# The first item's row maxima from a base and a rectified key difference, in a hybrid block on one core

## The chip, the cores and the metric

One core of a Trainium2 chip (trn2) runs the whole kernel as one program. The metric is the device time in microseconds (us) of one execution. Engines: PE is TensorE, DVE is VectorE, ACT is ScalarE, POOL is GpSimd, SP is SyncE, which here only issues transfers.

## The reference, cut to what matters

`x` is (2, 1024, 128) float32. Four sublayers with residuals follow one another:

```python
x = x + attn_a(layernorm(x))     # gated mixing with convolutions
x = x + ffn(layernorm(x))        # ternary weights, relu squared, 128 -> 512 -> 128
x = x + attn_b(layernorm(x))     # below
x = x + ffn(layernorm(x))

# attn_b: 16 heads of 8
qkv = x @ qkv_w.T + qkv_b
scores = einsum('hbds,hbdt->hbst', q, k) / sqrt(8)
w = softmax(scores, axis=-1)
attn = einsum('hbst,hbdt->hbsd', w, v)
return attn @ out_w.T + out_b
```

The softmax is taken over 1024 keys, so each of the 2 x 16 x 1024 query rows needs its largest score before its exponentials are formed. For one row the largest of all 1024 scores is max over t in 0..511 of max(q.k0[t], q.k1[t]), where k0 and k1 are the keys of the two halves of the sequence, and max(a, b) = a + relu(b - a).

## The kernel before, in words

Everything up to the second sublayer (the first ffn) is a pipeline over four chunks of 512 tokens. `take_tokens` (DVE) adds the ffn's result to `x`, `stats` and `norm` form the next normalisation, `turn_h` (PE) transposes a chunk, `turn_copy` (ACT) takes it out of PSUM into `hT`. From `hT` come q and k of a chunk (`qk(c, lo, hi)` on PE, two matmul products, one for q and one for k) and v (`v(c)`). `first_parts` (ACT) and `qk_out` (DVE, chunks 0 and 1) or `second_part` (POOL, chunks 2 and 3) split q and k into two float32r parts. SP then stores the parts to `q_scr` and `k_scr` in DRAM (`store_parts`) and loads them back in another layout (`load_k`, `load_q`, `load_quad`) into `qt[r]` and `kt[r]`, which hold four heads ("quad") with both parts side by side on the partitions.

The attention works in 16 items of four heads by 512 queries (`NI = 16`; item `hn` is quad `n = hn // 2`, half `hn % 2`). Each item has 16 units (`HT`): 128 queries of one head against 1024 keys. A unit is two matmuls of 62 rows by 512 columns into a pair of PSUM banks (`max_mm(u, 0)`, `max_mm(u, 1)`), and one `tensor_reduce` of DVE over the 1024 columns (`unit_max`) that writes one column of `mx`. Once the 16 units of an item are done, PE turns `mx` (`turn_max`), ACT takes its negative twice (`negate`), POOL forms the remainder (`split_shift`) and SP writes both into two rows of `qt` (`load_shift`), so that the score matmul of the exponentials subtracts the row maximum.

The loop over items on PE waits for that (`shift_in`). Its step `s` does two units of later row maxima (22 units ahead of the exponentials: `HT + LEAD`), four score matmuls (`exp_mm`) for ACT's exponentials, and the product with v of the step before (`pv`). The 22 units ahead of the loop are written out by hand among the last turns and projections: units 0 to 13 one by one, with `v(1)` to `v(3)`, `qk(2)`, `qk(3)` and `turn_h` between them, then units 14 to 21 in pairs, with three groups of matmuls that compute nothing needed (`keep_busy`). `m_banks` says which banks a unit uses, `m_free` which unit must have been read before. `E_TURN_MAX` and `E_EXP` number the uses of the banks of the exponentials.

Of the kernel before, what the change touches and what calls it, by code (L numbers as in the profile page):

```python
# [52 lines left out]
SCALE = float(HD) ** -0.5  # L53
NI = 2 * NQ
NR = 3
NPB = 4
# [7 lines left out]
MBANKS = ((4, 5), (6, 7))  # L64
EARLY_MBANKS = ((4, 5), (2, 3))
LEAD_MBANKS = ((6, 7), (0, 1), (2, 3), (4, 5), (6, 7), (2, 3), (4, 5), (6, 7))
HT = QH * TC
NU = NI * HT
LEAD = 6
PAIRED = 14  # L70
SPARE_BANKS = {HT: 2, HT + 2: 1, HT + 4: 1}
LEAD_READ = {HT: PAIRED, HT + 2: HT, HT + 4: HT}
TURN_FIRST_AT = HT + 2
TURN_MAX_STEP, TURN_MAX_AFTER = BT - LEAD // 2, 2
# [67 lines left out]

def e_bank(slot):
    if slot < E_LATE:
        return EBANKS[slot % len(EBANKS)]
    at = (slot - E_LATE) % (len(EBANKS) + len(LATE_EBANKS))
    return EBANKS[(E_LATE + at) % len(EBANKS)] if at < len(EBANKS) else LATE_EBANKS[at - len(EBANKS)]


def m_banks(slot):  # L150
    if slot < PAIRED:
        return EARLY_MBANKS[slot % 2]
    return LEAD_MBANKS[slot - PAIRED] if slot < HT + LEAD else MBANKS[slot % 2]

# [6 lines left out]
def build(nc, ins, out):  # L161
# [3 lines left out]
    with ctx:  # L165
# [3 lines left out]
        def sem(name):  # L169
# [74 lines left out]
        qt = [sb(f"qt{r}", [P, 2, RJ, CH], F32R) for r in range(NBUF)]  # L244
        kt = [sb(f"kt{r}", [P, RJ, 2, CH], F32R) for r in range(NBUF)]
        v4 = [val_f[:, r * BT * QH * VB:(r + 1) * BT * QH * VB].rearrange("p (t j w) -> p t j w", t=BT, j=QH)
              for r in range(NV)]
# [3 lines left out]
        pexp = [gate[:, 0, :, :], gate[:, 1, :, :], acc[:, 0, :, :], acc[:, 1, :, :]]  # L251
# [3 lines left out]
        attn = sb("attn", [P, NQ, HD, QH * BT])  # L255

        relu = gate_f[:, 0:NR * CH].rearrange("p (i c) -> p i c", i=NR)
# [61 lines left out]
        m_mm, m_read, shift_high, shift_split = sem("m_mm"), sem("m_read"), sem("shift_high"), sem("shift_split")  # L319
        attn_flat = sem("attn_flat")  # L320
        ao_biased, stored = sem("ao_biased"), sem("stored")

# [12 lines left out]
        def _(sp):  # L335
# [73 lines left out]

            sp.wait_ge(consts_ready, 2 * NBUF + 1)  # L410
            for r in range(NBUF):
# [11 lines left out]
            load_quad(1)  # L423
            store_parts(2)
            store_parts(3)
            load_shift(0)
            for n in range(NQ):
# [18 lines left out]
        def _(pool):  # L446
# [35 lines left out]
            for r in range(NBUF):  # L482
                pool.memset(qt[r][:, :, :, :].bitcast(F32), 0.0).then_inc(consts_ready, 1)
                pool.memset(kt[r][:, :, :, :].bitcast(F32), 0.0).then_inc(consts_ready, 1)
            pool.wait_ge(u_mm, 1)
            for r in range(NV):
# [33 lines left out]
            def split_shift(hn):  # L520
# [3 lines left out]
                pool.tensor_tensor(nm_s[:, 1, :], nm[:, :], nm_s[:, 0, :], ALU.subtract).then_inc(shift_split, 1)  # L524

            second_part(2, 0)
            second_part(2, 1)
            quad_v(0)
            second_part(3, 0)
            second_part(3, 1)  # L530
            quad_v(1)
            split_shift(0)
            for n in range(NQ):
# [10 lines left out]
        def _(act):  # L544
# [116 lines left out]

            def first_parts(c):

                for w in range(2):
                    act.wait_ge(qk_mm, 2 * c + w + 1)
                    if c >= 2:
                        act.wait_ge(scr_done[c % 2], STORED * (c // 2))
                    act.activation(qk_s[c % 2][:, w, 0, :].bitcast(F32R), bank(QK_BANKS[c][w]), ACT.Identity,
                                   bias=ob_T[:, ROW_B + BQ + w:ROW_B + BQ + w + 1]).then_inc(part0_ready, 1)
                    if c >= 2:  # L670
                        act.wait_ge(sq_ready, KH * NCH)
                        act.activation(qk_full[2 * (c - 2) + w], bank(QK_BANKS[c][w]), ACT.Identity,
                                       bias=ob_T[:, ROW_B + BQ + w:ROW_B + BQ + w + 1]).then_inc(full_ready, 1)

            def v_out(c):

# [3 lines left out]
                act.activation(v_tok[:, tiles, :], bank(6 + TOK_V[c] % 2).rearrange("p (i d) -> p i d", d=D),  # L680
                               ACT.Copy).then_inc(tok_read, 1)
# [53 lines left out]
            rectify(2, WIDE_F1, 0, 3, KH)  # L735
            first_parts(1)
            rectify_square(3)
# [12 lines left out]


# [14 lines left out]

            negate(0)
            act.activation(warm[:, :], ident[:, 0:1], ACT.Exp)
            for i in range(2):
                act.wait_ge(scr_done[i], 2 * STORED)  # L770
            for hn in range(NI):
                n, half = divmod(hn, 2)
                for s in range(BT):
                    step = hn * BT + s
                    if step >= NPB:
                        act.wait_ge(pv_mm, step - NPB + 1)
                    for at, j in enumerate(heads(hn, s)):
                        if (s, at) == (TURN_MAX_STEP, TURN_MAX_AFTER) and hn + 1 < NI:
# [25 lines left out]
        def _(dve):  # L804
# [223 lines left out]
            def unit_max(u):  # L1028
# [56 lines left out]
            qk_out(1, 0)  # L1085
            qk_out(1, 1)
            take_stats(2)
            norm(2, 2)
            take_tokens(TOK_F1, 3)
            unit_max(0)  # L1090
            dve.wait_ge(tok_read, TOK_F1[3] + 1)
            chunk_stats(2, 3)
            unit_max(1)
            norm(2, 3)
            for u in range(2, NU):
# [32 lines left out]
        def _(pe):  # L1128
# [235 lines left out]

            def v(c, lo=0, hi=TC):
                pe.wait_ge(turned, TURN_QKV + c + 1)
                tokens(TOK_V[c], lambda t: [(hT[:, c * CH + t * P:c * CH + (t + 1) * P], att_T[:, 2, :])], lo, hi)

# [13 lines left out]
            def max_mm(u, keys):  # L1382

                (n, half), x = divmod(u // HT, 2), u % HT
                c, jj, a = x // 4, x // 2 % 2, x % 2
                rows, r = slice(a * HALF, a * HALF + SHIFT_ROW), n % NBUF
                mm = pe.matmul(bank(m_banks(M_UNIT[u])[keys]), qt[r][rows, half, jj, c * P:(c + 1) * P],  # L1387
                               kt[r][rows, jj, keys, :], start=True, stop=True)
                if keys:
                    mm.then_inc(m_mm, 1)  # L1390
# [85 lines left out]
            pe.wait_ge(qk_read, 4)  # L1476
            fc(3, TURN_F1, WIDE_F1, 2, KH)
# [4 lines left out]
            unit(0)  # L1482
            turn_h(2, TURN_QKV + 2)
            unit(1)
            v(1)
            unit(2)
            qk(2, 0, 1)
            unit(3)
            qk(2, 1, 2)
            unit(4)  # L1490
            v(2, 0, 2)
            unit(5)
            v(2, 2, TC)
            unit(6)
            unit(7)
            pe.wait_ge(full_ready, 2)
            turn_h(2, TURN_QKV + 3)
            unit(8)
            v(3, 0, 2)
            unit(9)  # L1500
            qk(3, 0, 1)
            unit(10)
            unit(11)
            qk(3, 1, 2)
            unit(12)
            v(3, 2, TC)
            unit(13)

            pe.wait_ge(full_ready, 4)
            pe.wait_ge(tok_read, TOK_V[-1] + 1)  # L1510
            for u in range(PAIRED, HT + LEAD, 2):
                if u == TURN_FIRST_AT:
                    turn_max(0)
                if u > PAIRED:
                    pe.wait_ge(m_read, LEAD_READ[u])
                    keep_busy(SPARE_BANKS[u], 3)
                max_unit(u)
                max_unit(u + 1)
                for keys in range(2):
                    max_mm(u, keys)  # L1520
                    max_mm(u + 1, keys)
            for hn in range(NI):
# [73 lines left out]
```

## Time and profile before

| what | value |
|---|---|
| time, median of 3 runs | 517.49 us (517.01 to 519.97) |
| profiled execution, span from first to last instruction | 515.1 us |
| its own time | not recorded; the median lies 2.4 us above the span |
| PE, DVE, ACT, POOL busy | 96%, 87%, 70%, 14% of the span |
| first unit's matmul | 118.17 us |
| first matmul of the loop over items | 145.75 us |

An engine's busy share is that of its compute instructions. A matmul's end is modelled, so back-to-back matmuls overlap slightly in the records: the pieces of the chain of waits give the time from one start to the next, which is what a sum needs. "Granted clock" is the TensorE clock in the records, 1.00 for 2.4 GHz and 0.50 for 1.2 GHz.

### The profile page before, as it was taken

What the parts mean: (1) busy time and instruction counts of PE and PEld (TensorE: products, weight loads), DVE (VectorE), ACT (ScalarE), POOL (GpSimd) and SP (SyncE); (2) the same over time, 40 slices, a digit from 0 to 9 for tenths busy, and PEclk for the clock granted to TensorE, in tenths of its full rate; (3) what the DMA queues carried; (4) which work ended last, traced back from release to release, by engine and by line L of the source; (5) the groups of instructions that cost most, each with busy time, mean ns of one, the idle gap of its engine ahead of it and who ended that gap; (6) DMA issues with size and microseconds to landing.
All of it is one profiled execution on the core that took longest, in us unless ns stands there. A gap on an engine that the chain in (4) does not pass through costs nothing.

```text
span 515.1 us, 10408 instructions
## 1 busy us (share of the span) xinstructions
PE 492.9 (96%) x4170; PEld 228.3 (44%) x4170; DVE 448.2 (87%) x648; ACT 361.4 (70%) x698; POOL 72.8 (14%) x93
## 2 busy tenths in 40 slices
PE   7999999999889999999999999999999999998897
PEld 6454466665433333333333333333333333333576
DVE  5999979948989999999999999999999999922873
ACT  2817224456348888888888888888888888889531
POOL 4499800002300010001001000000000000000000
PEclk9999999999979999999999999999999999999999
DMA  8100000055200211002003003002000000000002
GB/s 207 52 3 2 6 3 2 1 208 174 109 1 20 67 49 38 2 24 62 3 3 83 3 3 83 3 1 70 17 1 3 2 2 3 1 3 0 1 20 63
DMA packets 14110, 17.97 MB, mean 35 GB/s; under 512 B 3599, under 2 KB 10174, under 8 KB 13550
## 3 DMA queue, kind: packets, MB, share of 16 engines
q1 hardware_dynamic: 13036, 16.58, 10.8%
q0 software_dynamic: 240, 0.46, 0.5%
q8 instruction: 33, 0.54, 0.4%
q10 hardware_dynamic: 786, 0.27, 0.2%
q14 instruction: 15, 0.12, 0.1%
HBM read 11.70 MB, written 5.24 MB: 33 GB/s over the span
## 4 chain that ended last, share of the span: by engine, by line
PE 86%; DVE 6%; ACT 4%; DMA 2%; SPq 1%; issue 1%; ACTq 0%
PE ps L1387 31%; PE ps L1438 26%; PE ps L1166 8%; PE ps L1176 7%; DVE mx L1037 4%; PE ps L1188 2%; PE ps L1405 2%; ACT gate L782 2%; PE ps L1153 2%; PE ps L1213 1%; PE ps L1199 1%; PE ps L1362 1%; PE ps L1224 1%; ACT acc L782 1%; DMA x<-in_L_attn_a_x 1%
## 5 line engine op out<-in xcount | busy, mean ns | idle before, releaser
L1037 DVE TENSOR_REDUCE mx<-ps 128x1 f32<-128x1024 f32 x256 | 311.9, 1224 | 13.3 <-PE ps L1387 10.7
L1387 PE MATMUL ps<-kt,qt 62*128 62x512 f32 x512 | 186.1, 449 | 4.5 <-DVE mx L1037 4.1
L1405 PE MATMUL ps<-qt,kt 64*128 64x512 f32 x512 | 183.9, 451 | 0.1
L782 ACT ACTIVATE acc<-ps 128x512 f32<-128x512 f32 x256 | 138.1, 602 | 26.7 <-PE ps L1405 21.6
L782 ACT ACTIVATE gate<-ps 128x512 f32<-128x512 f32 x256 | 138.2, 603 | 21.0 <-PE ps L1405 17.9
L1387 PEld LDWEIGHTS ps<-kt,qt 62*128 62x128 f32 x512 | 76.3, 186 | 102.0 <-DVE mx L1037 70.3
L1438 PE MATMUL ps<-gate,val 128*32 128x256 f32 (+1 forms) x976 | 81.3, 405 | 3.8 <-ACT gate L782 3.8
L1438 PE MATMUL ps<-acc,val 128*32 128x256 f32 (+1 forms) x976 | 80.5, 402 | 0.9 <-ACT acc L782 0.9
L1405 PEld LDWEIGHTS ps<-qt,kt 64*128 64x128 f32 x512 | 75.7, 186 | 11.4 <-ACT gate L782 5.1
L524 POOL TENSOR_TENSOR nm_s<-nm,nm_s 16x128 f32<-16x128 f32 x16 | 7.6, 475 | 251.3 <-ACT nm L759 251.3
L1438 PEld LDWEIGHTS ps<-gate,val 128*32 128x32 f32 x976 | 19.3, 108 | 47.4 <-issue 24.1
L1438 PEld LDWEIGHTS ps<-acc,val 128*32 128x32 f32 x976 | 19.2, 108 | 45.3 <-ACT acc L782 24.1
L1166 PE MATMUL ps<-hT,fc_T 128*128 128x512 f32 x64 | 29.7, 599 | 2.1 <-ACT hT L560 1.4
L1176 PEld LDWEIGHTS ps<-wp_T,acc 128*128 128x128 f32 x256 | 29.4, 192 | 1.9 <-issue 1.7
L1176 PE MATMUL ps<-wp_T,acc 128*128 128x128 f32 x256 | 29.6, 275 | 0.0
L954 DVE TENSOR_TENSOR x<-ps,x 128x512 f32<-128x512 f32 x12 | 8.3, 689 | 24.3 <-PE ps L1176 24.1
L689 ACT ACTIVATE gate<-ps 128x512 f32<-128x512 f32 x28 | 16.7, 597 | 15.0 <-PE ps L1166 15.0
L930 DVE SCALAR_TENSOR_TENSOR acc<-val,ksym,acc 128x512 f32<-128x512 f32 x32 | 23.6, 810 | 0.0
L1001 DVE TENSOR_TENSOR acc<-gate 128x512 f32<-128x512 f32 x28 | 18.7, 689 | 3.2 <-ACT gate L689 2.9
L471 POOL TENSOR_SCALAR xr<-x,xr_c,small 128x128 f32<-128x128 f32 x16 | 18.4, 1160 | 6.9 <-DVE small L906 6.9
L1166 PEld LDWEIGHTS ps<-hT,fc_T 128*128 128x128 f32 x64 | 11.4, 190 | 14.0 <-issue 11.0
L560 ACT ACTIVATE hT<-ps 128x512 f32<-128x512 f32 x14 | 8.3, 595 | 10.1 <-PE ps L1153 10.1
(189 smaller groups left out, 409.6 us busy)
## 6 DMA issues: line engine op xcount, KB each, us to landing
qt<-q_scr SPq DMA_DIRECT2D x64, 64.0 KB
kt<-k_scr SPq DMA_DIRECT2D x32, 128.0 KB
x<-in_L_attn_a_x SPq DMA_DIRECT2D x4, 256.0 KB, 5.5
q_scr<-attn SPq DMA_DIRECT2D x4, 256.0 KB, 2.3
k_scr<-attn SPq DMA_DIRECT2D x4, 256.0 KB, 2.5
q_scr<-gate SPq DMA_DIRECT2D x4, 256.0 KB, 2.1
k_scr<-gate SPq DMA_DIRECT2D x4, 256.0 KB, 2.5
qt<-nm_s SPq DMA_DIRECT2D x64, 4.0 KB
```

The source lines that it names most:

```text
L471: pool.tensor_scalar(xr[:, i, :], x[:, i, :], xr_c[:, i:i + 1], small[:, 0, 6, i:i + 1], ALU.mult, ALU.add).then_inc(xr_step, 1)
L689: act.activation(relu[:, n % NR, :], bank(2 + i % 4), ACT.Relu).then_inc(wide_read, 1)
L782: act.activation(pexp[step % NPB][:, j, :], bank(e_bank(slot)), ACT.Exp, scale=SCALE).then_inc(e_read, 1)
L930: ins = dve.scalar_tensor_tensor(out=dst, in0=src, scalar=ksym[:, k, j:j + 1], in1=dst, op0=ALU.mult, op1=ALU.add)
L1001: dve.tensor_tensor(r2_buf[:, c % 2, m, :], r, r, ALU.mult).then_inc(sq_ready, 1)
L1037: dve.tensor_reduce(mx[:, item % 2, at:at + 1], pair(lo), AX.X, ALU.max).then_inc(m_read, 1)
L1153: mm = pe.transpose(bank(i % 2)[:, t * P:(t + 1) * P], src(t), ident[:, :])
L1166: mm = pe.matmul(bank(2 + i % 4), w, a, start=(k == 0), stop=(k == len(pairs) - 1))
L1176: mm = pe.matmul(bank(6 + i % 2)[:, t * P:(t + 1) * P], a, w, start=(k == 0), stop=(k == len(group) - 1))
L1387: mm = pe.matmul(bank(m_banks(M_UNIT[u])[keys]), qt[r][rows, half, jj, c * P:(c + 1) * P], kt[r][rows, jj, keys, :], start=True, stop=True)
L1405: pe.matmul(bank(e_bank(slot)), kt[r][rows, jj, s // TC, s % TC * P:(s % TC + 1) * P], qt[r][rows, half, jj, :], start=True, stop=True).th ...
L1438: mm = pe.matmul(bank(O_BANK)[VW * j:VW * (j + 1), cols], v4[n % NV][:, s, j, lo:lo + VW], pexp[step % NPB][:, j, cols], start=first and l ...
```

## The change

The 16 units of the first item (`ND = HT`) are computed in another way; all later units stay as they were.

- `key_difference` (DVE, after `qk_out(1, 1)`) forms k1 - k0 of the first sequence in four 512-column operations and splits it in two float32r parts; `load_difference` (POOL) copies it by eight transfers into `kdt`, laid out as `kt` is. POOL clears `kdt` beforehand.
- A unit is now one matmul of q against the difference (bank 2 or 4) and one of q against k0 (bank 3, 5 or 6). ACT rectifies the first into one of three buffers `rise` (`rises`), and DVE adds the second and takes the maximum over 512 columns in one `tensor_tensor_reduce` (`unit_rise`).
- PE does the two matmuls of the difference of a pair of units, then the two of the base; `v(c)` is no longer split in two, and `v(2)`, `v(3)` use bank 7.
- The normalisation of the last chunk moves from ACT to POOL (`normed_last`), behind the eight transfers. `stds(2, 3)` moves up, `take_stats(3)` is whole again, ahead of unit 0.
- `qk(3)` moves behind unit 15: its halves stand between units 16 and 17 (ahead of `turn_max(0)`) and between 18 and 19. `first_parts(3)` follows `negate(0)` on ACT, `second_part(3)` follows `split_shift(0)` on POOL, `store_parts(3)` follows `load_shift(0)` on SP.
- The three `keep_busy` groups go. `turn_max(0)` uses bank 7. ACT's wait for the stored parts moves from ahead of the loop into step 2, and `pexp` takes its buffers in another order.

The core of the diff:

```diff
+            def key_difference():
+                settled(dve.scalar_tensor_tensor(out=kd_part, in0=bank(QK_BANKS[1][1]),
+                                                 scalar=ob_T[:, ROW_B + BK:ROW_B + BK + 1], in1=qk_s[0][:, 1, 0, :],
+                                                 op0=ALU.add, op1=ALU.subtract))
+                dve.sem_inc(kd_mid, 1)
+                settled(dve.tensor_tensor(kd_full, kd_part, qk_s[0][:, 1, 1, :], ALU.subtract))
+                settled(dve.tensor_copy(kd_s[0].bitcast(F32R), kd_full))
+                dve.tensor_tensor(kd_s[1].bitcast(F32R), kd_full, kd_s[0], ALU.subtract).then_inc(kd_ready, 1)
+
+            def unit_rise(u):
+                c, jj, a = u // 4, u // 2 % 2, u % 2
+                at = (2 * a + jj) * TC + c
+                dve.wait_ge(m_mm, M_UNIT[u] + 1)
+                dve.wait_ge(d_read, u + 1)
+                dve.tensor_tensor_reduce(out=rise[u % NRD], in0=bank(BASE_BANKS[u % len(BASE_BANKS)]), in1=rise[u % NRD],
+                                         scale=1.0, scalar=LOWEST, op0=ALU.add, op1=ALU.max,
+                                         accum_out=mx[:, 0, at:at + 1]).then_inc(m_read, 1)
...
+            def load_difference():
+                pool.wait_ge(consts_ready, 2 * NBUF + 2)
+                pool.wait_ge(kd_ready, 1)
+                for a in range(2):
+                    rows = slice(a * HALF, a * HALF + RJ * HD)
+                    for i in range(PARTS):
+                        for w in range(PARTS):
+                            at = a * HALF + i * PARTS * HD + w
+                            pool.dma_start(kdt[at:at + PARTS * HD - 1:PARTS, :, :].bitcast(F32),
+                                           kd_s[w][rows, :]).then_inc(kd_in, 16)
+            def normed_last():
+                pool.wait_ge(xn_ready, NCH * 2 + 3)
+                pool.wait_ge(coef_ready, 2)
+                for i in range(TC * (NCH - 1), NT):
+                    ins = pool.tensor_scalar(h[:, i, :], x[:, i, :], small[:, 2, 2, i:i + 1], small[:, 2, 3, i:i + 1],
+                                             ALU.mult, ALU.add)
+                ins.then_inc(xn_ready, 1)
...
+            def rises(lo, hi):
+                for u in range(lo, hi):
+                    if u == 0:
+                        act.wait_ge(kd_ready, 1)
+                    if u >= NRD:
+                        act.wait_ge(m_read, u - NRD + 1)
+                    act.wait_ge(d_mm, u + 1)
+                    act.activation(rise[u % NRD], bank(D_BANKS[u % len(D_BANKS)]), ACT.Relu).then_inc(d_read, 1)
...
+            stds(2, 3)
+            rises(0, 2)
             turn_copy(TURN_QKV + 2)
+            rises(2, 4)
             v_out(1)
-            stds(2, 3)
-            first_parts(2)
-            normed(2, 3)
+            rises(4, 6)
+            first_parts(2, 0, 1)
+            rises(6, 8)
+            first_parts(2, 1, 2)
+            rises(8, 10)
             v_out(2)
+            rises(10, 12)
             turn_copy(TURN_QKV + 3)
-            first_parts(3)
+            rises(12, 14)
             v_out(3)
+            rises(14, ND)
...
+                    if keys:
+                        if u >= len(D_BANKS):
+                            pe.wait_ge(d_read, u - len(D_BANKS) + 1)
...
+                    if u >= len(BASE_BANKS):
+                        pe.wait_ge(m_read, u - len(BASE_BANKS) + 1)
...
+            pe.wait_ge(qk_in[0], loads(0))
+            pe.wait_ge(kd_in, 16 * 2 * PARTS * PARTS)
+            rise_pair(0)
+            base_pair(0)
             turn_h(2, TURN_QKV + 2)
+            pe.wait_ge(tok_read, TOK_V[0] + 1)
+            rise_pair(1)
+            base_pair(1)
             v(1)
...
+            v(3)
+            rise_pair(7)
+            base_pair(7)
+            pe.wait_ge(d_read, ND)
+            unit(HT)
             qk(3, 0, 1)
+            pe.wait_ge(tok_read, TOK_V[-1] + 1)
+            turn_max(0)
+            unit(HT + 1)
+            pe.wait_ge(e_read, E_TURN_MAX[0] + 1)
+            unit(HT + 2)
             qk(3, 1, 2)
+            unit(HT + 3)
+            unit(HT + 4)
+            unit(HT + 5)
             pe.wait_ge(full_ready, 4)
```

The new `m_banks` gives units 16 to 21 the banks (4, 5), (2, 3), (6, 7), (2, 3), (4, 5), (6, 7).

## Rows read from the trace of the kernel before

**Rows 1.** The profile's page: the span and the busy time of each engine.
```profile
span 515.1 us, 10408 instructions
...
PE 492.9 (96%) x4170; PEld 228.3 (44%) x4170; DVE 448.2 (87%) x648; ACT 361.4 (70%) x698; POOL 72.8 (14%) x93
```

**Rows 2.** The chain of waits, 105 to 150 us: start us, us, what.
```profile
107.09 0.76 DVE gate L1011
...
113.73 4.39 DMA kt<-k_scr
...
118.17 0.73 PE ps L1387 x2
118.90 0.59 PE ps L1153 x4
119.49 0.66 PE ps L1387 x2
120.14 1.09 PE ps L1176 x8
...
121.89 1.06 PE ps L1362 x2
...
133.07 12.55 DVE mx L1037 x11
...
145.75 0.76 PE ps L1387
```

**Rows 3.** Groups of instructions, 118.1 to 145.7 us: busy us, mean ns, idle before.
```profile
L1037 DVE TENSOR_REDUCE mx<-ps 128x1 f32<-128x1024 f32 x22 | 25.4, 1216 | 2.0 <-PE ps L1387 1.7
...
L672 ACT ACTIVATE gate<-ps,ob_T 128x512 f32<-128x512 f32 x4 | 2.7, 679 | 0.0
```

**Rows 4.** VectorE in order of time: start us, us, instructions.
```profile
118.94 1.23 DVE L1037 TENSOR_REDUCE mx<-ps 128x1 f32<-128x1024 f32 x1 [1.19 <-PE ps L1387]
...
133.07 13.66 DVE L1037 TENSOR_REDUCE mx<-ps 128x1 f32<-128x1024 f32 x12 [0.48 <-PE ps L1387]
147.04 2.36 DVE L1037 TENSOR_REDUCE mx<-ps 128x1 f32<-128x1024 f32 x2 [0.31 <-PE ps L1387]
...
153.33 8.68 DVE L1037 TENSOR_REDUCE mx<-ps 128x1 f32<-128x1024 f32 x7 [0.33 <-PE ps L1387]
```

**Rows 5.** The page, costliest groups: VectorE on 512 columns, two tensors in.
```profile
L954 DVE TENSOR_TENSOR x<-ps,x 128x512 f32<-128x512 f32 x12 | 8.3, 689 | 24.3 <-PE ps L1176 24.1
...
L930 DVE SCALAR_TENSOR_TENSOR acc<-val,ksym,acc 128x512 f32<-128x512 f32 x32 | 23.6, 810 | 0.0
```

**Rows 6.** GpSimd in order of time: three transfer issues, sixteen normalisations.
```profile
1.71 1.76 POOL L453 DMA_DIRECT2D qkv_n<-in_L_attn_b_qkv_w  x3 [0.23 <-issue]
...
19.52 18.36 POOL L471 TENSOR_SCALAR xr<-x,xr_c,small 128x128 f32<-128x128 f32 x16 [6.91 <-DVE small L906]
```

**Rows 7.** Transfers of the whole kernel: KB each, median us to landing.
```profile
q_scr<-gate SPq DMA_DIRECT2D x4, 256.0 KB, 2.1
...
qkv_n<-in_L_attn_b_qkv_w POOLq DMA_DIRECT2D x3, 64.0 KB, 4.7
...
bv_bc<-in_L_attn_b_qkv_b POOLq DMA_DIRECT2D x1, 64.0 KB, 7.8
```

**Rows 8.** ScalarE in order of time, around the first turn of the row maxima.
```profile
140.32 0.27 ACT L758 ACTIVATE nm_s<-ps 16x128 fp32r<-16x128 f32 x1 [3.96 <-PE ps L1413]
...
140.76 1.28 ACT L768 ACT_TABLE_LOAD   x1
...
146.66 2.08 ACT L782 ACTIVATE gate<-ps 128x512 f32<-128x512 f32 x4 [4.41 <-PE ps L1405]
```

**Rows 9.** Busy time and granted clock, around the start of the loop.
```profile
140.00:142.30 2.30, 2.02 (x14) 1.50 (x15) 2.30 (x3) 1.91 (x4) 1.42 (x2) 1.00 0.01 2
142.30:145.70 3.40, 1.24 (x9) 0.66 (x7) 3.40 (x4) 0.00 (x0) 0.26 (x1) 0.97 0.02 4
...
145.70:152.50 6.80, 6.53 (x32) 2.50 (x32) 5.34 (x5) 4.25 (x8) 0.00 (x0) 0.51 0.00 0
```

More of the change, by code:

```diff
@@ L245, in build @@
         kt = [sb(f"kt{r}", [P, RJ, 2, CH], F32R) for r in range(NBUF)]
+        kdt = sb("kdt", [P, RJ, CH], F32R)
+        kd_s = [w[:, :, :].rearrange("p m d -> p (m d)") for w in (in_n, in_T)]
         v4 = [val_f[:, r * BT * QH * VB:(r + 1) * BT * QH * VB].rearrange("p (t j w) -> p t j w", t=BT, j=QH)
@@ L255, in build @@
         attn = sb("attn", [P, NQ, HD, QH * BT])
+        spare = xr[:, :, :].rearrange("p i d -> p (i d)").rearrange("p (n c) -> p n c", c=CH)
+        rise = [spare[:, i, :] for i in range(NRD)]
+        kd_part, kd_full = spare[:, 0, :], spare[:, 1, :]
         relu = gate_f[:, 0:NR * CH].rearrange("p (i c) -> p i c", i=NR)
@@ L320, in build @@
         attn_flat = sem("attn_flat")
+        kd_mid, kd_ready, kd_in = sem("kd_mid"), sem("kd_ready"), sem("kd_in")
+        d_mm, d_read = sem("d_mm"), sem("d_read")
         ao_biased, stored = sem("ao_biased"), sem("stored")
@@ L660, in stds, with first_parts @@
                 root(f, TC * c, TC * (c + 1))
-            def first_parts(c):
-                for w in range(2):
+            def first_parts(c, lo=0, hi=2):
+                for w in range(lo, hi):
                     act.wait_ge(qk_mm, 2 * c + w + 1)
@@ L767, in _ @@
             negate(0)
+            first_parts(3)
             act.activation(warm[:, :], ident[:, 0:1], ACT.Exp)
-            for i in range(2):
-                act.wait_ge(scr_done[i], 2 * STORED)
             for hn in range(NI):
@@ L776, in _ @@
                         act.wait_ge(pv_mm, step - NPB + 1)
+                    if step == NPB // 2:
+                        for i in range(2):
+                            act.wait_ge(scr_done[i], 2 * STORED)
                     for at, j in enumerate(heads(hn, s)):
@@ L1086, in _ @@
             qk_out(1, 1)
+            key_difference()
             take_stats(2)
             norm(2, 2)
[L1089 to L1093, printed above, removed]
+            take_stats(3)
+            unit_rise(0)
+            unit_rise(1)
             norm(2, 3)
-            for u in range(2, NU):
+            for u in range(2, ND):
+                unit_rise(u)
+            for u in range(ND, NU):
                 n, at = divmod(u, 2 * HT)
@@ L1363, in qk, with v @@
                               start=True, stop=True).then_inc(qk_mm, 1)
-            def v(c, lo=0, hi=TC):
+            def v(c):
                 pe.wait_ge(turned, TURN_QKV + c + 1)
-                tokens(TOK_V[c], lambda t: [(hT[:, c * CH + t * P:c * CH + (t + 1) * P], att_T[:, 2, :])], lo, hi)
+                pe.wait_ge(tok_read, TOK_V[c] - (0 if c > 1 else 1))
+                for t in range(TC):
+                    mm = pe.matmul(bank(V_BANKS[c])[:, t * P:(t + 1) * P], hT[:, c * CH + t * P:c * CH + (t + 1) * P],
+                                   att_T[:, 2, :], start=True, stop=True)
+                mm.then_inc(tok_mm, 1)
             pe.wait_ge(setup_ev, WP_READY)
@@ L1386, in max_mm @@
                 rows, r = slice(a * HALF, a * HALF + SHIFT_ROW), n % NBUF
+                if u < ND:
+                    if keys:
+                        if u >= len(D_BANKS):
+                            pe.wait_ge(d_read, u - len(D_BANKS) + 1)
+                        pe.matmul(bank(D_BANKS[u % len(D_BANKS)]), qt[r][rows, half, jj, c * P:(c + 1) * P],
+                                  kdt[rows, jj, :], start=True, stop=True).then_inc(d_mm, 1)
+                        return
+                    if u >= len(BASE_BANKS):
+                        pe.wait_ge(m_read, u - len(BASE_BANKS) + 1)
+                    pe.matmul(bank(BASE_BANKS[u % len(BASE_BANKS)]), qt[r][rows, half, jj, c * P:(c + 1) * P],
+                              kt[r][rows, jj, 0, :], start=True, stop=True).then_inc(m_mm, 1)
+                    return
                 mm = pe.matmul(bank(m_banks(M_UNIT[u])[keys]), qt[r][rows, half, jj, c * P:(c + 1) * P],
@@ L1476, in _ @@
             pe.wait_ge(qk_read, 4)
-            fc(3, TURN_F1, WIDE_F1, 2, KH)
+            fc(3, TURN_F1, WIDE_F1, 2, 3)
+            pe.wait_ge(kd_mid, 1)
+            fc(3, TURN_F1, WIDE_F1, 3, KH)
             proj(2, 0, TOK_F1)
```

84 lines of the change are left out of this document (40 added, 44 removed).

## Prediction

> **What bounds the kernel now.** The page comes first: PE is busy for 96% of the span, DVE for 87% [rows 1]. That is a mean over stages, and the change touches one stage, the 27.6 us from the first unit's matmul at 118.17 to the loop's first at 145.75. The loop behind it keeps its instructions, so whatever the change is worth is how much earlier the loop starts, plus what the first steps of the loop take. The chain of waits says what ends last here [rows 2]. A transfer into `kt` holds PE until 118.17; then the chain runs on PE alone (units at 0.66, a turn at 0.59, v at 1.09, half a qk at 1.06) until 133.07; then on DVE's reductions for 12.55 us until the loop starts. DVE's own sequence shows the same: its first unit waits for PE, and from 133.07 on twelve reductions stand back to back [rows 4]. So DVE is the last bound of the stage, but only of its second half: PE's own work fills the first. A halved reduction cannot give more than PE leaves.
>
> **The stage before, as a yardstick.** Twelve reductions take 13.66 us: (13.66 - 1.22) / 11 = 1.13 from one to the next. They are units 10 to 21, so unit 15 ends at 133.07 + 5 x 1.13 + 1.22 = 139.94, which is 21.8 us after the first matmul. ACT's first negation starts at 140.32 [rows 8], its turn (0.28) at 140.0, and the loop 5.75 us behind the turn. Unit 20, whose banks the loop's first unit needs, ends at 145.6: the shift's way through ACT, POOL and SP and DVE's lead units end together, so both have to be followed.
>
> **Removed and added, per unit.** DVE loses sixteen reductions of 1.216 us over 1024 columns [rows 3] and gets sixteen operations on 512 columns with two tensors read and one written. The trace has no such operation. Its nearest rows are the addition from PSUM and SBUF at 0.689 and the three-operand form with two SBUF tensors at 0.810 [rows 5]; the upper bound is the old 1.22. I take 0.75. The Trainium skill, page "Vector Engine (DVE) Microarchitecture Reference", section "7. Points that are easy to get wrong", says that the three-operand form with two SBUF sources that aren't bf16 runs at half rate. The row of that very form disagrees: 512 float32 columns in 0.810, where 1024 columns of the reduction take 1.216. PE's work per unit stays two matmuls, 0.66. ACT gets sixteen rectifications of 512 columns; four such reads of PSUM in a row take 2.08 [rows 8], and I take 0.55 each, 8.8 us in all.
>
> **The start.** `key_difference` begins when the last `qk_out` ends, 107.09 + 0.76 = 107.85 [rows 2]. Four operations: 0.8, 0.69, for the copy, which no row shows, no more than an addition's 0.69 and no less than half of it (I take 0.6), 0.69, with small gaps: `kd_ready` at about 110.8. DVE would otherwise wait for the projection until 113.5, so this costs it nothing. PE's wait for `kd_mid` (108.7) stands ahead of the fourth fc product, due at about 108.9: hidden. What is queued behind it on PE ends at 117.9, so a slip of 0.3 would also be free. Then POOL issues eight transfers. Three such issues took 1.76 [rows 6], so 0.57 each: the last begins at 110.8 + 7 x 0.57 = 114.8. Its landing is the disputed price. POOL's early loads landed after 4.7, one after 7.8; SP's stores after 2.1 [rows 7]; the `kt` load issued at 113.73 took 4.39 [rows 2]. These bounds give 116.9 to 119.5, with 122.6 as the worst row. I take the 4.39, as the row of the same stretch with the same queues filled: the difference is in at 119.2, where the keys are in at 118.17. The Trainium skill, page "DMA: Bandwidth & Descriptors", section "Anatomy of one DMA — SWDGE (gpsimd) path", puts such a transfer at about 2.0 us and its bytes over 436 GB/s. By it the difference would be there at about 116.9, hidden behind the keys, and the loop would start 1.0 us earlier than in my sum; no early transfer of POOL in this trace was that quick. So units start at T = 119.2, 1.0 us later than before.
>
> **From T to the sixteenth maximum.** PE's queue up to and with `v(3)`: 14 units x 0.66 = 9.2, two turns 1.2, three v 3.3, two halves of qk(2) 2.1, in all 15.8 us [rows 2]. I followed the waits between them: a pair's rectifications (2 x 0.55) lie beside PE's next piece each time, `rise_pair(5)` and `rise_pair(7)` are the tightest, and none costs more than 0.2. ACT's own load over the same time is 16 x 0.55 + two turns, three v (0.55 each) + four first parts at about 0.63 [rows 3] = 14.1 us, below PE's. ACT was idle enough before to take it, and is rid of the normalisation. Three `rise` buffers let ACT run three ahead of DVE, which needs 16 x 0.75 = 12. After `v(3)`: 0.17 to ACT, v_out 0.55, two rectifications 1.1, 0.1 to DVE, 0.75: the sixteenth maximum at T + 18.5 against 21.8 before. So 3.3 us of the reduction's saving (16 x 0.47 = 7.5) is left; PE's and ACT's own queues keep the rest.
>
> **From there to the loop.** By `m_free`, unit 16 uses banks 4 and 5, read last by unit 15, so PE waits for that maximum: T + 18.65. Unit 16 takes 0.66 and half a qk 1.06, and both now stand ahead of `turn_max(0)`, which comes at T + 20.4. That is 1.9 us behind the maximum, where before it was 0.1. With the same 5.75 us for the shift, the loop starts at T + 26.1. DVE: unit 16 from 19.4, unit 17 (PE from 20.65) from 21.35, then 1.18 for each: unit 20 ends at T + 26.1 as well. SP, ACT and POOL do the shift first and qk(3)'s parts behind it, so the shift keeps its price. ACT's first parts of chunk 3 end at T + 24.5, held by PE's second half of qk(3); the wait on `full_ready` is passed before PE has put out unit 21. ACT's table load (1.28) ends at 26.0, just in time. Result: T + 26.1 = 145.3 against 145.75: 0.45 us gained.
>
> **Moved steps that I cost at nothing.** `normed_last` on POOL: sixteen such operations took 18.36 [rows 6], so four take 4.6, from T + 3.1 to 7.8; PE needs them at T + 12.8. On POOL nothing queued behind it is due before T + 12. The parts of chunk 3 are stored by about T + 28.1 (the last issue at 26, 2.1 to land [rows 7]); ACT needs their buffers in step 2, not before T + 30.3. That cover is 2 us; beyond it every us is paid. Clearing `kdt` lies some 50 us ahead.
>
> **The clock.** The loop's first 6.8 us ran at a granted clock of 0.51, that is 1.2 GHz; it fell after a stretch of 3.4 us in which PE was busy for 1.24 [rows 9]. For what it cost: the fifth unit of the loop began on DVE at 153.33, 7.6 us behind the start. With DVE at 1.2 a unit (the seven from 153.33 take 8.68) it would be 1.2 + 4 x 1.2 = 6.0. So the slow clock cost 1.6 us. After the change PE has in the 7.5 us ahead of the loop six units, a qk and a turn, 6.4 us of work with 1.0 idle at most in one piece, where before it had 3.3 us of work in the last 5.7 [rows 9]. I think it more likely than not that the clock stays at 2.4 GHz, although the `keep_busy` matmuls are gone. Sum: -0.45 - 1.6 = -2.1 us on the span of 515.1, and the same on the median of 517.49, since what lies around the span isn't touched: 515.4.
>
> **The rivals.**
> - The clock falls all the same, by the waits of PE ahead of `rise_pair(7)` and unit 16 or in the last 1.0 us. For it: the matmuls that kept PE busy are gone. Then only 0.45 is left: 517.0.
> - The difference comes late (slower than before). Eight transfers from POOL in a row, with the worst landing of the trace, 7.8 [rows 7]: 122.6. PE then has nothing from 117.9 on, 4.7 us, twice what it idled in the 5.7 us ahead of the loop's fall of clock (2.4), and would start the units at 1.2 GHz. T moves by 3.4 beyond my sum, and some 7 us at half the rate cost PE, which bounds there, another 3.4: 515.4 + 6.8 = 522.2; with the fall ahead of the loop too, 523.8. It turns from gain to loss once the landing is over about 6.5 us (4.39 + 2.1), sooner if the clock falls. Against it: those loads came at the start, among many from DRAM.
> - The new DVE operation costs as the old one (by the skill's rule above, or by a second instruction for the maximum): 16 x 1.18 + 0.35 for a norm from T + 1.2, the sixteenth maximum at T + 20.4 instead of 18.5: 517.3, or 518.9 with the fallen clock. The change then does not do what it says, since the reduction is no cheaper.
> - The stored parts of chunk 3 hold ACT in step 2: a landing of 4.4 instead of 2.1 just fits the cover, so 516 at most.
>
> **How the numbers follow.** Forecast 0.42; clock falls 0.24; late difference 0.13; dear operation 0.12; held ACT or something unseen 0.09. The likeliest is 515.4; its own range is 513.9 (difference hidden, 0.5 less elsewhere) to 516.2. For 8 in 10 I take 513.5 to 521.8, which leaves out the worse half of the late difference and mishaps beyond. Three runs of this kernel spread by up to half a per cent, and about 1% is what can be told from no change. Below 512.3 would need 5 us, more than the stage can lose even with hidden landing and full clock (3.3 + 1.6): 0.04. Above 522.7: part of the second rival and the unseen, 0.08. Within 1%: 0.88.
>
> **What would show it.** In the changed trace: PE's first difference matmul near 119.2 (later: the second rival; 118.2: the skill's figure); the new operation near 0.75; ACT's rectifications without gaps after `v(3)`; `turn_max(0)` 1.9 us behind the sixteenth maximum; loop start near 145.3; granted clock at 1.00 in the first steps. I am wrong above all if the landing or the clock goes the other way, or if PE's and ACT's hand-offs, each counted at 0.1 to 0.2, add up to more than a us.

## The result, and the profile after

The change made the kernel slower by 0.4%: 520.35 us median of 20 runs (517.37 to 524.0) against 517.58 (516.02 to 519.97), ratio 1.004 with a 95% interval of 1.0024 to 1.0055. The prediction said 515.4. The time lies inside the stated range and within 1%, but the change went the other way than forecast: 2.8 us lost where 2.1 were to be gained. Now and then an execution of any kernel takes over 1.5% longer than its fastest; the ratios here and below leave such ones out, and none is exactly the quotient of the medians beside it.

The profiled execution has a span of 520.1 us against 515.1. Only half of that is the change. The same reciprocal of `norm_o`, late in the loop, starts at 442.32 in the trace before and at 444.83 after: +2.5 us, which agrees with the medians (+2.8). The other 2.5 us come behind the loop, where the granted clock stood at 0.66 from 478 to 488 us in this one execution. Executions of several kernels below have such a fall there (0.68 from 470 to 480 us in e5, whose time is 2.6 us under that of the kernel before), so it is not counted as the change's. No run isolates it.

The chain of waits of the changed kernel (start us, us, what), which answers to [rows 2]:

```profile
107.02 0.75 DVE gate L1067
...
111.20 3.98 POOL kdt L548 x7
115.18 5.03 DMA kdt<-in_T
...
120.35 0.50 PE ps L1472 x2
...
135.06 0.44 ACT us L717
135.56 0.60 ACT xr L782
...
137.75 0.70 PE ps L1480 x2
138.45 2.01 PE ps L1439 x2
140.45 0.21 PE ps L1506
140.67 1.73 PE ps L1480 x3
142.40 2.00 PE ps L1439 x2
...
145.61 2.35 DVE mx L1093 x2
...
148.09 0.76 PE ps L1480
```

POOL's issues and the last landing hold the first unit until 120.35 (118.17 before). ACT's rectifications end the first item. Then PE's own work is on the chain: half a qk takes 2.0 where [rows 2] has 1.06, and the loop starts at 148.09 (145.75 before). DVE in the same trace, in order of time, for [rows 4]:

```profile
124.13 0.69 DVE L1111 CUSTOM_DVE_ANT_0 xr<-ps,xr 128x512 f32<-128x512 f32 x1
124.75 0.09 DVE L1111 DVE_READ_ACCUMULATOR2_ANT mx<- 128x1 f32 x1
...
136.91 0.69 DVE L1111 CUSTOM_DVE_ANT_0 xr<-ps,xr 128x512 f32<-128x512 f32 x1
...
138.49 1.23 DVE L1093 TENSOR_REDUCE mx<-ps 128x1 f32<-128x1024 f32 x1 [0.88 <-PE ps L1480]
141.85 2.35 DVE L1093 TENSOR_REDUCE mx<-ps 128x1 f32<-128x1024 f32 x2 [2.14 <-PE ps L1480]
145.59 3.48 DVE L1093 TENSOR_REDUCE mx<-ps 128x1 f32<-128x1024 f32 x3 [1.38 <-PE ps L1480]
149.38 2.35 DVE L1093 TENSOR_REDUCE mx<-ps 128x1 f32<-128x1024 f32 x2 [0.31 <-PE ps L1480]
151.96 1.23 DVE L1093 TENSOR_REDUCE mx<-ps 128x1 f32<-128x1024 f32 x1 [0.22 <-PE ps L1480]
154.12 1.22 DVE L1093 TENSOR_REDUCE mx<-ps 128x1 f32<-128x1024 f32 x1 [0.94 <-PE ps L1480]
155.98 4.93 DVE L1093 TENSOR_REDUCE mx<-ps 128x1 f32<-128x1024 f32 x4 [0.64 <-PE ps L1480]
```

The sixteenth maximum ends at 137.60, 2.3 us earlier than the 139.94 of before. But the six lead units, which before stood back to back on DVE, now wait for PE for 0.88, 2.14 and 1.38. The windows (length, busy us of PE, weight loads, DVE, ACT and POOL, granted clock, DMA share, GB/s) say why; they answer to [rows 9]:

```profile
120.00:122.00 2.00, 1.65 (x9) 0.99 (x9) 0.33 (x1) 1.09 (x3) 0.00 (x0) 0.83 0.52 135
122.00:126.00 4.00, 4.00 (x17) 2.90 (x18) 2.54 (x10) 2.48 (x5) 1.74 (x4) 0.66 0.51 129
126.00:137.70 11.70, 9.59 (x44) 5.01 (x42) 7.82 (x24) 9.68 (x19) 3.24 (x3) 1.00 0.32 113
137.70:139.50 1.80, 1.75 (x4) 0.90 (x5) 1.01 (x1) 0.00 (x0) 0.00 (x0) 0.69 0.05 9
139.50:148.00 8.50, 6.90 (x15) 2.69 (x13) 4.97 (x6) 4.32 (x8) 3.87 (x5) 0.50 0.18 66
148.00:155.00 7.00, 6.62 (x34) 2.52 (x34) 5.54 (x5) 4.30 (x8) 1.02 (x1) 0.50 0.19 73
478.00:488.00 10.00, 8.24 (x25) 3.78 (x18) 5.58 (x20) 3.94 (x8) 0.00 (x0) 0.66 0.00 0
```

The clock falls twice, first behind the idle time ahead of the first pair (117.85 to 120.35), then behind the one ahead of unit 16 (135.7 to 137.75). The second time it stays at 1.2 GHz until 155, through the rest of the lead (what PE does between the sixteenth maximum and the loop) and the loop's first steps. Before, it was low for 6.8 us only [rows 9].

### The profile page after: what moved, and what is told of

Same layout as the page of the kernel before. It is cut to its first block, busy times and chain, and to the rows that moved or that the text cites. A ratio compares the mean times of both kernels' runs of the same rounds, so it can differ in the third digit from the quotient of the medians.

```text
span 520.1 us, 10450 instructions
## 1 busy us (share of the span) xinstructions
PE 495.6 (95%) x4152; PEld 229.5 (44%) x4152; DVE 444.0 (85%) x668; ACT 368.3 (71%) x710; POOL 80.0 (15%) x106
## 4 chain that ended last, share of the span: by engine, by line
PE 87%; DVE 4%; ACT 4%; DMA 2%; issue 2%; POOL 1%; SPq 0%; DVEq 0%; POOLq 0%; ACTq 0%
PE ps L1480 30%; PE ps L1531 27%; PE ps L1243 8%; PE ps L1253 6%; DVE mx L1093 2%; PE ps L1265 2%; PE ps L1498 2%; PE ps L1439 2%; PE ps L1230 2%; PE ps L1290 1%; PE ps L1276 1%; PE ps L1301 1%; ACT acc L838 1%; DMA kdt<-in_T 1%; DMA x<-in_L_attn_a_x 1%
## 5 line engine op out<-in xcount | busy, mean ns | idle before, releaser
L1093 DVE TENSOR_REDUCE mx<-ps 128x1 f32<-128x1024 f32 x240 | 293.4, 1224 | 16.2 <-PE ps L1480 14.0
L1480 PE MATMUL ps<-kt,qt 62*128 62x512 f32 x480 | 177.9, 455 | 5.4 <-DVE mx L1093 3.3
L1480 PEld LDWEIGHTS ps<-kt,qt 62*128 62x128 f32 x480 | 73.4, 189 | 101.0 <-DVE mx L1093 69.5
L1243 PE MATMUL ps<-hT,fc_T 128*128 128x512 f32 x64 | 31.7, 633 | 2.1 <-ACT hT L596 1.4
L1111 DVE CUSTOM_DVE_ANT_0 xr<-ps,xr 128x512 f32<-128x512 f32 x16 | 10.4, 688 | 7.7 <-ACT xr L782 7.4
```

What stands on the lines that cost most here:

```text
L1243: mm = pe.matmul(bank(2 + i % 4), w, a, start=(k == 0), stop=(k == len(pairs) - 1))
```

## The experiments

Each was run beside the kernel before: e1 to e4 on one chip, e5 to e8 on a second, e9 to e12 on a third (medians of before 518.16, 517.30 and 517.59). The first row and the changed kernel's are from the result. Kernels of one group compare directly; across groups the kernel before itself moved by 0.9 us. Each has twelve executions, e5 seven, e6 and e7 six. All edits but e8's start from the changed kernel. The milestones are from one profiled execution each: the first unit's matmul T, the end of the sixteenth maximum, `turn_max(0)`, the loop's first matmul, and the late reciprocal. In the two kernels with the old reductions the sixteenth maximum stands in a row of reductions without gaps: for before it is worked out from their pace (139.94, as in the prediction), for e8 it is left out.

| kernel | time, median | ratio to before on its chip (95%) | T | 16th max | turn | loop | reciprocal |
|---|---|---|---|---|---|---|---|
| before | 517.58 | | 118.17 | 139.94 | 140.00 | 145.75 | 442.32 |
| changed | 520.35 | 1.0040 (1.0024, 1.0055) | 120.35 | 137.60 | 140.25 | 148.09 | 444.83 |
| e1 start, 18 | 520.83 | 1.0029 (1.0003, 1.0054) | 121.63 | 137.93 | 141.06 | 148.90 | 444.97 |
| e2 lead, 14 | 518.02 | 1.0000 (0.9980, 1.0020) | 119.91 | 138.75 | 141.72 | 147.49 | 444.09 |
| e3 both | 518.58 | 1.0006 (0.9986, 1.0025) | 121.75 | 138.06 | 141.03 | 146.81 | 443.28 |
| e4 no difference | 517.78 | 0.9997 (0.9976, 1.0019) | 119.17 | 135.48 | 138.38 | 146.23 | 442.69 |
| e5 sized, 9+8+6 | 514.66 | 0.9935 (0.9913, 0.9958) | 120.46 | 136.74 | 138.48 | 144.25 | 438.51 |
| e6 turn first | 513.94 | 0.9927 (0.9902, 0.9952) | 119.75 | 136.03 | 136.19 | 143.11 | 437.37 |
| e7 split queue | 512.47 | 0.9903 (0.9880, 0.9927) | 119.02 | 135.33 | 135.48 | 142.38 | 436.65 |
| e8 before + 6 | 515.36 | 0.9962 (0.9943, 0.9982) | 117.87 | | 139.71 | 145.45 | 439.76 |
| e9 changed again | 519.91 | 1.0032 (1.0011, 1.0054) | 119.84 | 138.72 | 141.85 | 149.69 | 445.79 |
| e10 start, 9 | 516.71 | 0.9998 (0.9972, 1.0024) | 119.85 | 136.17 | 137.90 | 143.67 | 439.41 |
| e11 lead, 8 | 516.72 | 0.9990 (0.9965, 1.0015) | 121.83 | 140.17 | 141.91 | 147.68 | 444.32 |
| e12 lead and end, 8+6 | 515.51 | 0.9951 (0.9928, 0.9975) | 119.66 | 136.78 | 138.53 | 144.30 | 438.58 |

**First group: is it the clock, the late difference, or the order of the lead?**

```diff
+            keep_busy(IDLE_BANK, 18)                              # e1, e3
             pe.wait_ge(qk_in[0], loads(0))
             pe.wait_ge(kd_in, 16 * 2 * PARTS * PARTS)
...
+            keep_busy(0, 14)                                      # e2, e3
             pe.wait_ge(d_read, ND)
             unit(HT)
```

```diff
-            pe.wait_ge(kd_in, 16 * 2 * PARTS * PARTS)             # e4
...
-                                  kdt[rows, jj, :], start=True, stop=True).then_inc(d_mm, 1)
+                                  kt[r][rows, jj, 1, :], start=True, stop=True).then_inc(d_mm, 1)
```

> The changed kernel with 18 matmuls of 128 columns that compute nothing needed, put ahead of the waits for the keys and the difference (PE idles there for 2.5 us, and the granted clock was 0.50 from 122 to 124 us). Theory 1, the clock: the first pairs of units run at 1.00, and unit 15's maximum comes some 0.7 us earlier than its 17.2 us behind the first unit's matmul; the fall ahead of the loop stays, so the time is 0.5 to 1 us below the changed kernel's 520.35. Theory 2, the late difference alone: the first matmul stays at 120.4 and nothing else moves, 520.4. Theory 3, the order of the lead (unit 16 and a half of qk(3) ahead of the turn): as theory 2.

> The changed kernel with 14 matmuls of 128 columns that compute nothing needed behind the last base pair, where PE idled from 135.7 to 137.75 us and the granted clock fell at 138.7. Theory 1, the clock: it stays at 1.00 through the lead or falls later; the lead from the turn to the loop's first matmul takes 5.8 us instead of 7.84, and the loop's first steps cost 1.6 us less: 517 or below. Theory 2, the late difference: the time stays near 520. Theory 3, the order of the lead: the lead stays near 7.8 us even at full clock, and the time near 520.

> The changed kernel with both groups of needless matmuls, 18 ahead of the first pair and 14 behind the last. Theory 1, the clock: both falls are gone, 516 to 516.5, below the kernel before. Theory 2, the late difference alone makes the loss (2.2 us of the start): 519 or more. Theory 3, the order of the lead: 519 or more, with the turn 2.4 us behind the sixteenth maximum.

> The changed kernel with the first matmul of each of the first 16 units taken against the second half's keys instead of the difference, so PE doesn't wait for the difference's transfers (they are still made); the first item's maxima are then not the reference's. Theory 2, the late difference: the first unit's matmul moves from 120.35 to 118.2, PE has no idle time there, and the time falls by 2.2 us to 518 or below, more if the early fall of the clock goes too. Theory 1, the clock: the early fall goes with the idle time, but the fall ahead of the loop stays; 518 to 518.5. Theory 3, the order of the lead: 518.2 likewise, with the lead from the sixteenth maximum to the loop unchanged at 10.6 us.

The groups of e1 and e3 were too long: 18 matmuls took 4.18 us, so T moved out to 121.63 and 121.75. All three clock expectations missed in time: e1 has 520.83 where 519.4 to 519.9 was expected, e2 518.02 instead of 517 or below, e3 518.58 instead of 516 to 516.5. In e2 and e3 the clock still fell behind the loop's start (to 0.50 from 148 to 155 us and from 147 to 153), which the expectations had not allowed for. Still they show the price of the early fall: from T to the sixteenth maximum e1 takes 16.3 us, the changed kernel 17.25, and e9, where the early fall lasted longer, 18.9. e2 shows the price of the second fall on the lead. PE in e2 (in order of time):

```profile
136.78 3.39 PE L1210 MATMUL ps<-ident 128*128 128x128 f32 x28
140.10 0.73 PE L1480 MATMUL ps<-kt,qt 62*128 62x512 f32 x2
141.72 0.27 PE L1506 MATMUL ps<-ident,mx 128*16 128x128 f32 x1
...
147.49 0.47 PE L1480 MATMUL ps<-kt,qt 62*128 62x512 f32 x1 [1.67 <-DVE mx L1093]
```

From the turn to the loop it takes 5.77 us, as the kernel before (5.75); the changed kernel, e1, e4 and e9 take 7.84 or 7.85, all at a granted clock of 0.50. Theory 3's claim that the lead stays at 7.8 us at full clock falls: those 2.07 us are the clock's. e2 came out some 2 us below the changed kernel though its needless group ended 1.4 us after the maximum it was to wait for (138.75 to 140.10).

e4 (the first item's maxima are not the reference's) shows what waiting for the difference costs. PE no longer waits for it, and the reciprocal comes 2.1 us earlier than in the changed kernel (442.69; the time is 517.78). The clock stays at 1.00 through the first item and falls only behind it (to 0.50 from 136 us), with the same 2.06 us of idle time ahead of unit 16 as in the changed kernel. T moved only to 119.17, where 118.2 was expected, 1.0 later than in the kernel before. The chain of waits of e4:

```profile
114.17 4.96 DMA kt<-k_scr
```

The keys' own last load takes 4.96 where [rows 2] has 4.39: it was issued 0.44 later and landed 1.0 later, beside the eight transfers. That these held it up is likely from their overlap, but no run left them out.

**Second group: needless matmuls sized to the idle times, then the order, then the queue; and the clock of the kernel before.**

```diff
+            keep_busy(IDLE_BANK, 9)                               # ahead of the wait for keys and difference; e7: 5
...
+            keep_busy(0, 8)                                       # behind base_pair(7)
             pe.wait_ge(d_read, ND)
...
             pe.wait_ge(full_ready, 4)
+            keep_busy(0, 6)                                       # ahead of the loop
```

```diff
             pe.wait_ge(d_read, ND)                                # e6, e7
-            unit(HT)
-            qk(3, 0, 1)
             pe.wait_ge(tok_read, TOK_V[-1] + 1)
             turn_max(0)
+            unit(HT)
             unit(HT + 1)
+            qk(3, 0, 1)
```

```diff
+            act.wait_ge(kd_ready, 1)                              # e7, on ACT; POOL issues the other four
+            for a in range(2):
+                for i in range(PARTS):
+                    at = a * HALF + i * PARTS * HD
+                    act.dma_start(kdt[at:at + PARTS * HD - 1:PARTS, :, :].bitcast(F32),
+                                  kd_s[0][a * HALF:a * HALF + RJ * HD, :]).then_inc(kd_high, 16)
             stds(2, 2)
```

```diff
+            keep_busy(1, 6)                                       # e8, the kernel before
             for hn in range(NI):
```

> The changed kernel with three groups of needless matmuls, sized to PE's idle times at 0.23 us each: 9 ahead of the first pair (idle 2.5 us), 8 behind the last base pair (idle 2.06 us), 6 behind unit 21 (idle 1.7 us). The groups of 18 and 14 of the runs before had held the clock but had themselves taken 4.2 and 3.4 us. Theory 1, the clock: no fall in the stage, the first pair at 120.4, unit 15's maximum at 136.9, the turn at 139.5, the loop at 145.3 and its first steps at 1.00 as well; the time 2.8 us (stage) and 1.6 us (first steps) below the changed kernel, 516 to 516.5. Rival, the late difference and the order of the lead alone: 518 to 519, however full the clock.

> The run with sized needless matmuls, and the turn of the first maxima ahead of unit 16 and of the first half of qk(3), which had stood between the sixteenth maximum and the turn for 1.7 us at full clock. If that order costs what it delays: the turn at 137.8 instead of 139.5, and the loop when DVE has read unit 20, at about 144.5, 0.8 us before the run without it. If DVE's lead units bound the loop's start anyway: no difference.

> As the run with the turn first, with the difference's eight transfers split over two queues: four issued by POOL, four by ACT, which is idle from 111.7 to 115.7 us. Theory 2, the late difference: the last issue begins at about 113.7 instead of 115.2, the first pair at 119 instead of 120.4, and everything behind 1.2 to 1.4 us earlier. Rival: the landing is held by the loads of keys and queries in the same engines, the last transfer still lands at 120, and nothing is gained.

> The kernel before with six needless matmuls behind unit 21, where PE waits 1.5 us for the loop and the granted clock then falls to 0.50 for 6.8 us. It prices that fall alone: by the sum of the prediction 1.6 us (the loop's first steps at 1.00), 515.9 against 517.5. Rival: the loop's first steps are bound by DVE, so the slow clock costs less than 1 us there, or the clock falls somewhere else instead.

e5 comes out 2.6 us below the kernel before (514.66 where 516 to 516.5 was expected, the loop at 144.25 instead of 145.3), with the same arithmetic, the same late difference (T = 120.46) and the same order as the changed kernel; only 23 matmuls that compute nothing are added. Its windows:

```profile
118.10:136.80 18.70, 17.75 (x99) 11.27 (x97) 11.57 (x41) 13.57 (x27) 4.98 (x7) 1.00 0.36 127
136.80:144.20 7.40, 7.11 (x30) 3.58 (x29) 5.97 (x6) 4.32 (x8) 3.43 (x4) 1.00 0.20 74
144.20:150.00 5.80, 5.05 (x44) 2.03 (x44) 5.80 (x6) 4.80 (x10) 1.48 (x2) 1.00 0.23 90
```

and DVE from unit 17 on, sixteen reductions without a gap, where the changed kernel's waited for PE:

```profile
139.45 18.91 DVE L1093 TENSOR_REDUCE mx<-ps 128x1 f32<-128x1024 f32 x16 [0.60 <-PE ps L1480]
```

The rival (518 to 519 whatever the clock) falls. e8 sets the scale: holding the clock ahead of the loop gives the kernel before 1.9 us by itself. Its window over the loop's start:

```profile
146.00:150.00 4.00, 3.29 (x30) 1.28 (x28) 4.00 (x5) 3.76 (x8) 0.00 (x0) 1.00 0.02 4
```

So with the clock held in both, the change as written is worth 515.36 - 514.66 = 0.7 us in the medians and 1.2 in the profiles (the loop at 144.25 against 145.45, the reciprocal at 438.51 against 439.76). The 0.7 is inside the spread of the two, and the intervals of the two ratios overlap.

e6 moved the turn from T + 18.0 to T + 16.4, but the loop only from T + 23.8 to T + 23.4: DVE's six lead units end last then, as the second half of its expectation said. The 1.1 us of the loop's start are mostly the earlier T of that execution. Its gain over e5 (0.7 us) is not clear of their intervals.

e7's first pair starts at 119.02, 1.4 us before e5's, and the needless group, not the transfer, ended last ahead of it:

```profile
117.80 1.28 PE L1217 MATMUL ps<-ident 128*128 128x128 f32 x10
119.02 0.50 PE L1479 MATMUL ps<-kdt,qt 62*128 62x512 f32 x2
```

It is the version that clearly beats the kernel before both as it is (0.9903, 0.9880 to 0.9927) and with its clock held, by 2.9 us and with intervals that don't overlap. Against e6 it is 1.5 us ahead, but their intervals overlap.

**Third group: the parts of the clock's share by themselves**, with the changed kernel on the same chip. e10 has only the nine matmuls ahead of the first pair, e11 only the eight behind `base_pair(7)`, e12 those eight and the six ahead of the loop.

> The changed kernel itself, unchanged, on the same chip as the three single edits below: 2.5 to 3 us above the kernel before on every theory.

> Only the nine needless matmuls ahead of the first pair. Theory 1 by parts: the first pairs run at 1.00, which gains some 1 us at the turn, but the fall ahead of the loop stays: 1 us below the changed kernel. Rival: the early slow clock is hidden by ACT, no gain.

> Only the eight needless matmuls behind the last base pair. Theory 1 by parts: from the turn to the loop 5.8 us instead of 7.84, and unit 16 and the half of qk(3) ahead of the turn 1 us quicker; 2 to 3 us below the changed kernel. Rival: the clock falls a little later all the same, less than 1 us.

> The eight and the six behind unit 21. Theory 1 by parts: the loop's first steps run at 1.00 too, which gives back some 1.7 us more than the eight alone; 4 us below the changed kernel. Rival: the loop's first steps are bound by DVE, less than 1 us more.

Against e9 (519.91), the eight in the lead give 3.2 us (expected 2 to 3) and with the six behind them 4.4 (expected 4). The nine at the start give 3.2 too, where 1 was expected: an expectation missed. e10's profile, PE ahead of unit 16 and two windows:

```profile
136.32 0.69 PE L1480 MATMUL ps<-kt,qt 62*128 62x512 f32 x2 [2.06 <-DVE mx L1111]
138.00:140.00 2.00, 2.00 (x8) 0.89 (x6) 1.40 (x2) 1.56 (x4) 0.54 (x2) 1.00 0.02 6
146.00:150.00 4.00, 4.00 (x26) 1.37 (x28) 2.97 (x3) 2.51 (x5) 0.00 (x0) 0.57 0.00 0
```

The idle time ahead of unit 16 is the same 2.06 us as in the changed kernel's, yet the clock stays at 1.00 through the lead and falls only at 146 us. So the idle time just ahead of unit 16 does not alone decide the second fall. Nor does the early fall: e1 and e4 had none, and the second came. What does stays open; e10's twelve runs are split, eight with a mean granted clock of 0.986 or more (515.7 to 516.9) and four at 0.977 to 0.983 (518.9 to 521.4), which is the changed kernel's own range. The parts therefore don't add up: the nine give 3.2 us alone, but e12 without them (515.51, ratio 0.9951) and e5 with them (514.66, 0.9935) can't be told apart. e12 kept the early fall, with 17.1 us from T to the sixteenth maximum against 16.3 in e5, but its T was 0.8 earlier.

## Why the prediction was wrong, step by step

**The step that failed: the clock.** The prediction put it as more likely than not that the clock stays at 2.4 GHz up to the loop and in its first steps, from 6.4 us of PE work in the last 7.5. It fell at 121 and at 138.7 us, and e5 shows what the falls cost against the same kernel: the reciprocal at 438.51 instead of 444.83, 6.3 us in the profiles, 5.7 in the medians. From the milestones, 1.0 of that lies between T and the sixteenth maximum, 0.9 up to the turn, 2.1 up to the loop and 2.5 behind it (T was 0.1 later in e5). The first rival named the place (PE's wait ahead of unit 16) but priced only the loop's first steps (517.0). It had no price for a fall in the lead, which makes each half qk and each lead unit longer while DVE waits (2.07 us from the turn to the loop), nor for one ahead of the first pair (0.9 to 2.6).

The stretch that the forecast looked at was the wrong one. Its 7.5 us begin at unit 16, so they leave out PE's idle time just ahead of it: by the prediction's own sum PE has nothing from T + 15.8 + 1.3 to T + 18.65, 1.5 us, and it idled for 2.06. Nor was the idle time in the stretch "1.0 at most in one piece": it was 1.69, ahead of the loop.

**Under it, PE's work was mis-sized.** I counted a unit at 0.66 us. The pair of units of the change takes row halves of the array, 0 to 61 and 64 to 125, and two such matmuls run together. PE in the changed kernel, at full clock:

```profile
125.00 0.50 PE L1472 MATMUL ps<-kdt,qt 62*128 62x512 f32 x2
125.34 0.39 PE L1477 MATMUL ps<-kt,qt 62*128 62x512 f32 x2
125.66 1.13 PE L1439 MATMUL ps<-hT,att_T 128*128 128x512 f32 x2
```

Four matmuls, two units, take 0.66 from start to start; seven pairs are 4.6 us, not 9.2. The trace before had this in its own pairs, which I had not used:

```profile
138.60 0.73 PE L1387 MATMUL ps<-kt,qt 62*128 62x512 f32 x4
```

So PE was not the bound up to `v(3)` that I took it for; on the chain it is ACT's copy, ACT's rectifications and the hand-off to DVE that end the first item. From 126.0 to 135.7 PE's records show almost no gap (busy for 9.59 us of 9.69), but waits stretch some of them (the two difference matmuls at 128.63 take 0.99, where those at 125.00 take 0.50). The last pair done in 0.66 instead of 1.32 accounts for 0.7 of the 2.06 us ahead of unit 16; the rest is the wait for ACT and DVE behind `v(3)`. No run gave PE its work back at the old pace, so that the saved work brought on the slow clock is argued; that matmuls put into the idle times keep it up is shown.

**The difference's landing**: 5.03 us instead of the 4.39 taken; the profiles where it could be read have 4.26 to 6.25, seven of them, all below the 7.8 of the second rival. These are the last of the eight; the median over all eight in the changed kernel's profile is 2.8 and 3.0 (two groups of four). POOL's first issue began at 111.20, 0.4 us later than summed: the difference was ready at 110.47, 0.3 earlier than summed, but the hand-off to POOL took 0.7 and was counted at nothing. T was 1.15 late. The figure of the Trainium skill ("DMA: Bandwidth & Descriptors", section "Anatomy of one DMA — SWDGE (gpsimd) path"), about 2.0 us and the bytes, falls short of all of these; here the measurement decides. The keys came 1.0 us later in e4, beside the eight transfers, a cost that the prediction did not have.

**From T to the sixteenth maximum**: 18.5 predicted, 17.25 measured with the slow clock in it, 16.3 at full clock. **The turn** was to come 1.9 us behind the maximum: 2.65 at half clock, 1.74 in e5. **To the loop** 5.75: 7.84 and 5.77 (e5). **The loop's first steps**: the slow clock was priced at 1.6; in e8 the loop's fifth unit begins 5.4 us behind the loop's start instead of 7.6, which makes it 2.1, and e8's reciprocal is 2.56 earlier, 0.3 of it from its earlier start; the time gained 1.9. Added up from the rows, the fifth unit of the loop was forecast at 151.3 and began on DVE at 155.98: 1.15 from T, -1.25 to the maximum, 0.75 to the turn, 2.09 to the loop, 1.9 in the steps. With the clock held (e5) the same terms give 1.3, -2.2, -0.2 and 0.0, so the loop began 1.1 us earlier than forecast: the mis-sized pairs more than made up for the late difference. That e5's time (514.66) is near the forecast's 515.4 is so in part luck.

**Right**: the new operation, 0.69 and a read of the maximum of 0.08 to 0.09, one every 0.61 to 0.62 us when nothing holds it (0.75 was taken). The rule of the Trainium skill on half rate ("Vector Engine (DVE) Microarchitecture Reference", section "7. Points that are easy to get wrong") does not touch it: one of its two tensors comes from PSUM, and 512 columns take 0.69. The rival of a dear operation is out. So is the one of the stored parts: behind its first exponential ACT waits for PE alone, 1.08 us at most. `kd_mid` delayed nothing on PE, whose queue ended at 117.85 as before (117.9). `key_difference` itself is on the chain to T, as summed. `normed_last` took 1.74 instead of the 4.6 summed.

## What to carry to other kernels

Here the lighter reductions brought the sixteenth maximum 2.3 us forward, and the idle times that the new order opened on PE cost more than that. So look in the windows at the granted clock behind every new idle time of PE, and price a fall for everything that PE then does on the chain, not only for the next steps. Before crediting an operation on another engine, give the kernel before the same needless matmuls; here they were worth 1.9 us to it and left 0.7 us for the change, which its intervals can't tell from nothing. Needless matmuls have to fit the gap: too long ones held the clock and still cost what they ran over.

## What the runs showed of the hardware that I had not expected

- Two matmuls of 62 rows on different row halves, into different banks, run side by side: four in 0.66 us, where two on the same rows take 0.66 as well [rows 2].
- Needless matmuls of 128 by 128 in float32 (two records each) take 0.22 us for each one more, and some 0.3 once per group: three in 0.94 (the kernel before), six in 1.60, eight in 2.05, fourteen in 3.39. Sized by 0.23 each, a short group comes out longer than meant.
- POOL's four normalisations of 128x128 took 1.74 us, 0.44 each, against 1.15 each for the sixteen of [rows 6], the same operation with its operands in other places. Why wasn't tried.
- The same kernel shows falls of the clock at different places: in the changed kernel's two profiles the early one ends at 125 and at 128 us. Idle times of 1.75 us (e2), 1.82 (e9), 2.02 (e12), 2.50 (changed) and 3.73 (e11) ahead of the first pair were followed by the early fall; the 1.22 of e4 was not.
